# Two mixture-of-experts layers around a gated complex scan on 8 cores: layer-1 bias, gate and second-layer shift carried otherwise, reciprocal roots moved to GpSimd, mixing moved to VectorE

### What does this kernel compute?

```python
def ffn(x):                                   # used twice, E = 4 experts, D = 256, top 2
    scores = xf @ gate_W + gate_b
    weights = softmax(top_k(scores, 2))
    def expert(...):
        h = relu(layernorm(xf @ w1 + b1, g1, be1))
        return layernorm(h @ w2 + b2, g2, be2)
    return sum(weights * expert_out) + xf
def attn(x):                                  # a = a_real + i a_imag
    xn = x / norm(x) * gamma * sqrt(D)
    q, k, v, a, g = xn @ wq, xn @ wk, xn @ wv, xn @ wa, xn @ wg
    decay = sigmoid(abs(a)) * exp(i * angle(a))
    y = complex_scan(decay, k * v)
    return (q * real(y) * silu(g)) @ wo
x = x + 0.5 * ffn(layernorm(x))
x = x + attn(layernorm(x))
x = x + 0.5 * ffn(layernorm(x))
```

### What was edited?

- Layer 1 has no bias matmul. x is copied out of its transpose with 1 added, and the weights are centered with a column term besides the row means, so that b1 falls out of the same product. The column term comes from new matmuls (`first_sums`) in the set-up. The gate's four columns stand beside expert 2 in w1, so the gate is part of layer 1, which has now three PSUM tiles for a token tile (260, 256 and 512 columns) where it had two of 512.
- be2 is kept as three bf16 parts of 12 rows each, and the routing weights are split on GpSimd into three bf16 parts; the transpose of the weights and the shift are bf16 matmuls.
- All reciprocal roots (of x, of layer 1, of layer 2, of the scan's input) are an addition and a power on GpSimd, where ScalarE had a logarithm and an exponential.
- All mixing into x is `mix_on_vector`; seven of the calls had been on GpSimd.
- The angle: the sign of the real part goes into `im`, the phase is kept in quarter turns, and `half_turns` is gone.
- The order of calls on all engines, the banks, the order of the loads and the zero matmuls are new (158 in place of 189, counted where the calls of `warm` stand).

```diff
         def layer1(pe, r, n):
...
             for k in range(KT):
                 tok = slice(k * PT + j * P, k * PT + (j + 1) * P)
-                pe.matmul(bank[:], xT[r % 2][:, tok], w1[:, k, at], start=k == 0, stop=False, skip_group_check=True)
-            if r == 0:
-                pe.wait_ge(bias_loaded, 16 * 3)
-            pe.matmul(bank[:], ones[:], bias[:, 0, 2 * eh:2 * eh + 2, :].rearrange("r e f -> r (e f)"),
-                      start=False, stop=True, skip_group_check=True).then_inc(S["l1"], 1)
+                m = pe.matmul(bank_of("l1", r, n)[:, 0:end - first], xT[r % 2][:, tok], w1[:, k, first:end], start=k == 0,
+                              stop=k == KT - 1, skip_group_check=True)
+            m.then_inc(S["l1"], 1)
-        def gate_scores(pe, r):
...
         def shift(pe, r):
-                m = pe.matmul(bank_of("shift", r)[:, j * D:(j + 1) * D], wT[:, j * P:(j + 1) * P], be2s[:],
+                m = pe.matmul(bank_of("shift", r)[:, j * D:(j + 1) * D], wT[:, j * P:(j + 1) * P], be2x[:],
...
-        def rsqrt(act, r, v, t, scale, done, base):
-            act.activation(t, v, ACT.Ln, scale=scale, bias=eps[:]).then_inc(done, 1)
-            act.wait_ge(done, base + 1)
-            act.activation(r, t, ACT.Exp, scale=-0.5).then_inc(done, 1)
+        def rsqrt(pool, r, v, t, least, done, base):
+            pool.tensor_scalar(t, v, least, 0.0, ALU.add, ALU.add).then_inc(done, 1)
+            pool.wait_ge(done, base + 1)
+            pool.tensor_tensor(r, t, power[:, 0:r.shape[1]], ALU.pow).then_inc(done, 1)
...
+        def rstd_a(pool, r, j):
+            run = 2 * r + j
+            pool.wait_ge(S["sq"], run * E + E)
+            after(pool, S["norm23"], run * 2)
+            after(pool, S["norm01"], run * 2)
+            rsqrt(pool, r_a[:], ssq_a[:], ln_a[:], D * EPS, S["rstd"], 2 * run)
         def x_copy(act, r):
-            act.activation(xT[r % 2][:], bank_of("x", r)[:], ACT.Copy).then_inc(S["xT"], 1)
+            act.activation(xT[r % 2][:], bank_of("x", r)[:], ACT.Copy, bias=1.0).then_inc(S["xT"], 1)
...
-        def mix_on_pool(pool, r, j):
...
+        def split_weights(pool, r):
+            c = Chain(pool, S["wsplit"], N_SPLIT, r)
+            pool.wait_ge(S["route"], (r + 1) * N_ROUTE)
...
+            for i in range(3):
+                to = wsp[r % 2][:, :, :, i, :]
+                m = pool.tensor_scalar(to, (w if i == 0 else wrest[:]).unsqueeze(2).to_broadcast([P, 2, 3, E]), 1.0, 0.0,
+                                       ALU.mult, ALU.add)
+                if i < 2:
+                    c.link(m)
+                    c.link(pool.tensor_tensor(wrest[:], w if i == 0 else wrest[:], to[:, :, 0, :], ALU.subtract))
...
+        def first_sums(pe, t):
+            at = bank_of("prep", t)[:, 0:end - first]
+            pe.matmul(at, unit[:], c1[:, first:end], start=True, stop=False, skip_group_check=True)
+            for k in range(KT):
+                m = pe.matmul(at, part[:], w1[:, k, first:end], start=False, stop=k == KT - 1, skip_group_check=True)
...
         def left(dve, b):
-            dve.tensor_scalar(flip[b % 2], scan_bank("ar", b)[:], 0.0, -2.0 / math.pi, ALU.is_lt, ALU.mult).then_inc(A["flip"], 1)
+            dve.tensor_scalar(flip[b % 2], scan_bank("ar", b)[:], 0.0, 2.0, ALU.is_lt, ALU.mult).then_inc(A["flip"], 1)
         def copy_im(dve, b):
-            dve.tensor_copy(im[b % 2], scan_bank("ai", b)[:]).then_inc(A["im"], 1)
+            dve.scalar_tensor_tensor(im[b % 2], flip[b % 2], 1.0, scan_bank("ai", b)[:], ALU.subtract, ALU.mult)\
+               .then_inc(A["im"], 1)
         def phase(dve, b):
-            dve.wait_ge(half_done[b], 1)
...
-            c.link(dve.scalar_tensor_tensor(sqa[s], flip[s], 1.0 / math.pi, sqa[s], ALU.add, ALU.mult))
+            c.link(dve.tensor_scalar(sqa[s], sqa[s], -4.0 / math.pi, None, ALU.mult))
```

More of the change, by code:

```diff
@@ L83, in macaron_kernel @@
         tiny = sb("tiny", [P, 1])
-        eps = sb("eps", [P, 1])
-        eps2 = sb("eps2", [P, 1])
+        power = sb("power", [P, E])
         ones = sb("ones", [P, P], BF16)
+        ident16 = sb("ident16", [P, P], BF16)
+        part = sb("part", [P, P])
+        unit = sb("unit", [1, P])
         zeros = sb("zeros", [P, PT], BF16)
-        bias = sb("bias", [P, 2, E, D], BF16)
+        bias = sb("bias", [P, E, D], BF16)
         keep = sb("keep", [P, 1])
-        bmean = sb("bmean", [2 * E, 1])
+        bmean = sb("bmean", [4 * E, 1])
+        csum = sb("csum", [P, E])
+        shift1 = sb("shift1", [P, KT, E])
         wmeans = sb("wmeans", [P, 2, 2, KT * 2])
@@ L167, in macaron_kernel, with cols1 @@
         ratio_done = [sem(f"at_ratio_{b}") for b in range(BLOCKS)]
-        n2_done, den_done, half_done, back_done, forth_done = (
-            [sem(f"at_{n}{b}") for b in range(BLOCKS)] for n in ("n2_", "den_", "half_", "back_", "forth_"))
+        n2_done, den_done, back_done, forth_done = (
+            [sem(f"at_{n}{b}") for b in range(BLOCKS)] for n in ("n2_", "den_", "back_", "forth_"))
         block = ctx.enter_context(nc.Block())
         AT = {
[L173 to L177, removed]
[11 rows of a table removed]
-        }
+            "x": (0, 5, 5, 6, 7, 0),
+            "wtr": (5, 0, 3, 6, 1, 3),
+            "shift": (1, 2, 7, 4, 0, 2),
+            "rows": (0,),
+            "prep": (3, 5, 2),
[11 rows of a table added]
+        }
+        FIRST_TILES = ((2,), (3,), (0, 1))
+        TILE_COLS = ((0, D + E), (D + E, 2 * D + E), (2 * D + E, 4 * D + E))
+        SQUARED = (0, 1, 2, 4)
+        def cols1(t, e):
+            first = TILE_COLS[t][0] + FIRST_TILES[t].index(e) * D
+            return slice(first, first + D)
         def bank_of(what, r, n=None):
@@ L254, in x_transpose @@
             m.then_inc(S["xtr"], 1)
-        def gate_scores(pe, r):
-            if r == 0:
[L258 to L264, removed]
         def layer1(pe, r, n):
-            j, eh = n // 2, n % 2
+            j, t = divmod(n, 3)
             if n == 0:
@@ L314, in layer2 @@
             if r == 0:
-                pe.wait_ge(w_ready[1][eh], 2 * KT)
+                pe.wait_ge(w2_ready[eh], 2 * KT)
+                pe.wait_ge(bias_loaded, 16 * 3)
             bank = bank_of("l2", r, n)
-            pe.matmul(bank[:], ones[:], bias[:, 1, 2 * eh:2 * eh + 2, :].rearrange("r e f -> r (e f)"),
+            pe.matmul(bank[:], ones[:], bias[:, 2 * eh:2 * eh + 2, :].rearrange("r e f -> r (e f)"),
                       start=True, stop=False, skip_group_check=True)
@@ L347, in norm_x, with base_x, scores @@
                                   ALU.subtract, ALU.mult).then_inc(S["xf"], 1)
+        def base_x(dve, r):
+            xs = xp(pair_of(r))
             dve.wait_ge(S["xf"], 2 * r + 2)
             dve.scalar_tensor_tensor(xs, xf[:], 0.5, xs, ALU.mult, ALU.add).then_inc(S["base"], 1)
[L351 to L355, removed]
+        def scores(dve, r, j):
+            rc = route_chain(dve, r, j)
+            dve.wait_ge(S["sq"], 2 * E * r + E * j + 1)
+            copied = dve.tensor_copy(sc[:, j], bank_of("l1", r, 3 * j)[:, D:D + E])
+            if j == 0:
+                rc.done(copied)
+            else:
+                rc.link(copied)
         def compare(dve, r):
-            c = route_chain(dve, r, 1)
+            c = route_chain(dve, r, 2)
             if r == 0:
-                dve.wait_ge(consts, 9)
+                dve.wait_ge(consts, N_CONSTS)
             mine = sc[:].unsqueeze(3).to_broadcast([P, 2, E, E])
@@ new lines, in first_sums @@
+        def first_sums(pe, t):
+            first, end = TILE_COLS[t]
+            pe.wait_ge(consts, N_CONSTS)
+            pe.wait_ge(c1_loaded, 16 * 3)
+            pe.wait_ge(w1_loaded[t], 16 * (2 if t != 1 else 1))
+            at = bank_of("prep", t)[:, 0:end - first]
+            pe.matmul(at, unit[:], c1[:, first:end], start=True, stop=False, skip_group_check=True)
+            for k in range(KT):
+                m = pe.matmul(at, part[:], w1[:, k, first:end], start=False, stop=k == KT - 1, skip_group_check=True)
+            m.then_inc(w1_summed[t], 1)
@@ new lines, in first_means, with first_shift @@
+        def first_means(act, t, e):
+            act.wait_ge(w1_loaded[t], 16 * (2 if t != 1 else 1))
+            for k in range(KT):
+                act.activation(junk[:, 4 * k + e], w1[:, k, cols1(t, e)], ACT.Copy, scale=-1.0 / D,
+                               accum_out=wmeans[:, 0, e // 2, k * 2 + e % 2:k * 2 + e % 2 + 1]).then_inc(w1_means[t], 1)
+        def first_shift(dve, t):
+            c, n = Chain(dve, w1_shift[t], 2, 0), len(FIRST_TILES[t])
+            e0 = FIRST_TILES[t][0]
+            dve.wait_ge(w1_summed[t], 1)
+            sums = bank_of("prep", t)[:, 0:n * D].rearrange("p (e f) -> p e f", e=n)
+            c.link(dve.tensor_reduce(csum[:, e0:e0 + n], sums, AXX, ALU.add))
+            dve.wait_ge(w1_means[t], n * KT)
+            mean = wmeans[:, 0].rearrange("p h (k e) -> p k h e", k=KT)[:, :, e0 // 2, e0 % 2:e0 % 2 + n]
```

(148 more changed lines are left out.)

793 lines of the change are left out of this document (380 added, 413 removed), and 22 rows, old and new, of the table AT.

### Where does the old version spend its time?

One profiled execution on the slowest core, in us unless ns is written; L12 is line 12 of the kernel. 1 busy time (PEld: TensorE's weight loads), 2 busy tenths in 40 slices (PEclk: granted clock), 3 DMA queues, 4 the chain that ended last, 5 costly groups with the idle time before them and its releaser, 6 DMA issues.

```text
span 203.5 us, 3026 instructions; the slowest of 8 cores (199.0 to 203.5 us)
## 1 busy us (share of the span) xinstructions
PE 189.5 (93%) x922; PEld 138.7 (68%) x922; DVE 127.8 (63%) x315; ACT 149.9 (74%) x453; POOL 65.1 (32%) x89
## 2 busy tenths in 40 slices
PE   5999999999999999999989999969789898999990
PEld 3864558567985767888858888758564676566870
DVE  0677744354179575486895597997498546176085
ACT  2488995998677989999895959902389844879562
POOL 8800000001704402698556600901300700018800
PEclk9999999999999999999997999999999999999698
DMA  5659940000000000000000000000000000000001
GB/s 134 181 148 192 290 151 0 0 0 3 0 0 2 0 3 2 0 2 3 0 2 0 0 0 3 0 0 0 0 5 0 0 0 2 3 0 3 23 31 46
DMA packets 6631, 6.25 MB, mean 31 GB/s; under 512 B 1058, under 2 KB 6488, under 8 KB 6616
## 3 DMA queue, kind: packets, MB, share of 16 engines
q1 hardware_dynamic: 6504, 6.05, 11.0%
q10 hardware_dynamic: 16, 0.01, 0.1%
q0 software_dynamic: 96, 0.01, 0.0%
HBM read 5.53 MB, written 0.52 MB: 30 GB/s over the span
## 4 chain that ended last, share of the span: by engine, by line
PE 71%; DVE 11%; ACT 7%; issue 6%; POOL 3%; DVEq 0%; POOLq 0%; ACTq 0%
PE bank L322 19%; PE bank L276 17%; PE bank L556 9%; PE bank L234 6%; PE bank L306 5%; PE bank L294 3%; PE bank L317 2%; PE bank L279 2%; PE bank L583 2%; DVE kvb L654 2%; PE bank L262 2%; DVE kvc L654 2%; DVE phi L632 1%; PE bank L252 1%; DVE shared L412 1%
## 5 line engine op out<-in xcount | busy, mean ns | idle before, releaser
L322 PE MATMUL bank<-w,hT 128*128 128x256 f32 x192 | 46.1, 384 | 0.0
L276 PE MATMUL bank<-w,xT 128*128 128x512 f32 x96 | 45.5, 596 | 0.4 <-ACT w L853 0.4
L480 ACT ACTIVATE junk<-bank 128x256 bf16<-128x256 f32 x96 | 35.8, 384 | 11.2 <-PE bank L322 9.0
L322 PEld LDWEIGHTS bank<-w,hT 128*128 128x128 f32 x192 | 37.2, 194 | 6.4
L528 POOL TENSOR_TENSOR shared<-shared,alpha 128x256 f32<-128x256 f32 x7 | 4.3, 614 | 76.4 <-DVE shared L412 40.7
L276 PEld LDWEIGHTS bank<-w,xT 128*128 128x128 f32 x96 | 17.4, 190 | 15.7 <-issue 14.6
L234 PE MATMUL bank<-zeros 128*128 128x256 bf16 x189 | 24.2, 290 | 2.2 <-POOL zeros L937 2.2
L504 ACT ACTIVATE hT<-bank,cols 128x256 f32<-128x256 f32 x48 | 23.7, 569 | 2.9 <-PE bank L306 2.9
L412 DVE TENSOR_TENSOR shared<-bank,g2b 128x512 f32<-128x512 f32 x24 | 16.3, 686 | 14.8 <-ACT junk L480 14.5
L234 PEld LDWEIGHTS bank<-zeros 128*128 128x128 bf16 x189 | 19.6, 104 | 6.4 <-POOL zeros L937 2.2
L480 ACT ACTIVATION_READ_ACCUMULATOR junk<-bank 128x1 f32 x96 | 20.1, 209 | 0.0
(11 more groups left out here) (154 smaller groups left out, 335.6 us busy)
## 6 DMA issues: line engine op xcount, KB each, us to landing
w<-in_L_ffn_W SPq DMA_DIRECT2D x8, 256.0 KB, 4.8
x<-in_x SPq DMA_DIRECT2D x4, 256.0 KB, 7.1
g2b<-in_L_ffn_g SPq DMA_DIRECT2D x1, 512.0 KB, 8.9
out_x<-x SPq DMA_DIRECT2D x4, 128.0 KB, 1.7
w_ar<-in_L_attn_wa SPq DMA_DIRECT2D x1, 256.0 KB, 9.8
w_ai<-in_L_attn_wa SPq DMA_DIRECT2D x1, 256.0 KB, 9.2
w_k<-in_L_attn_wk SPq DMA_DIRECT2D x1, 256.0 KB, 8.7
w_v<-in_L_attn_wv SPq DMA_DIRECT2D x1, 256.0 KB, 8.2
```

What stands on the lines that cost most here:

```text
L276: pe.matmul(bank[:], xT[r % 2][:, tok], w1[:, k, at], start=k == 0, stop=False, skip_group_check=True)
L322: m = pe.matmul(bank[:, (e % 2) * D:(e % 2 + 1) * D], hT[r % 2][:, e, tok], w2[:, h, e * D:(e + 1) * D], start=False, stop=e % 2 == 1 and ...
L480: act.activation(junk[:, to + e, :], bank[:, e * D:(e + 1) * D], ACT.Square, accum_out=sums[:, e:e + 1]).then_inc(signal, 1)
```

### How fast was the old version?

| what | value |
|---|---|
| time, median of 3 (lowest, highest) | 205.05 us (203.53, 205.06) |
| the profiled execution: its time, span of its slowest core | 205.23 us, 203.5 us |
| spans of the 8 cores, granted TensorE clock | 199.0 to 203.5 us, 0.979 to 0.994 |
| busy over the span: TensorE, ScalarE, VectorE, GpSimd | 189.5, 149.9, 127.8, 65.1 us |
| TensorE busy in 25 to 100 us | 75.0 of 75 us |
| ScalarE, VectorE, GpSimd busy in 75 to 100 us | 24.1, 15.8, 16.0 of 25 us |
| TensorE's chain in order of time | layer 1 from 12.9 us, unbroken to 97.7 us; again from 163.7 to 198.5 us |
| between 97.7 and 163.7 us | the chain runs mostly through VectorE, ScalarE and GpSimd |
| zero matmuls of L234 | 189, 24.2 us busy |
| ScalarE table loads | 12, of 1.28 us each |

### Faster or slower?

Change in run time: +2.3%.

The changed kernel takes 209.45 us (median; 208.14 to 209.55) against 205.06 us (203.53 to 205.28) for the kernel before: 1.023 times, 95% interval 1.015 to 1.032. It is slower by about 4 us where 10 us less was forecast.

The account below looks back on a forecast made before the run. TensorE was taken to bound both mixture stages, with a chain of latencies in the scan between. 13 us off TensorE, less 1 set-up, 0.3 last root and 3 waits, plus 1 scan: about 10 us, so 195 us, 189 to 201 in 8 of 10.

Parts of the forecast that it names:

- 0.6 to 0.8 us for the addition and the power of a root on GpSimd: All 36 reciprocal roots: estimated from a small GpSimd operation of 0.39 us, plus two crossings, so each root comes a little later.
- 3 us in all for waits: Whole kernel: waits for reciprocal roots and the tightly packed ScalarE cost perhaps 3 us of the 13 us.
- The strongest way to the other side: GpSimd's power over 1.5 us stalls TensorE in each of 12 token tiles; end near 208 us; chance of slower 0.05.
- What left TensorE: Layer-1 bias 4.5 us, gate scores 3.5 us, f32 shift 5 us: together 13 us, nearly all on the path.
- That TensorE set the first mixture stage: Both mixture stages: TensorE sets the time, its chain unbroken 12.9 to 97.7 us, nearly so 163.7 to 198.5 us.
- The set-up: Ahead of layer 1: the column sums needed there make it begin about 1 us later.
- VectorE "has room": VectorE gains 28 mixing steps of 0.48 us, 13.6 us, in stages where it has room.
- 18 us off ScalarE: 36 logarithm-exponential pairs of 0.5 us leave, some 12 us in the first mixture stage; ScalarE should keep up with TensorE.
- The scan: Scan stage between the mixture stages: gains about 1 us from fewer small operations in its chain.

Follow-up runs that it names:

- run 4: Not a follow-up: fifth of the kernel's six runs (0 to 5), in the last mixture stage; its x transposes start at 145.9 us before, 147.4 after (core 0).
- run 5: Not a follow-up: last of the kernel's six runs (0 to 5), in the last mixture stage; its x transposes start at 167.1 us before, 170.3 after (core 0).

### Why was the prediction wrong?

**The main cause.** The changed kernel took 209.45 us where 195 us was forecast and the kernel before takes 205.06 us, mainly because the power on GpSimd takes 1.05 us for 128x4 values and 0.71 us for 128x2, where I had put 0.39 us for it. It stands in the middle of all 36 normalizations, and the matmuls wait for these. With the power alone replaced by a product of 0.19 to 0.24 us the kernel took 193.5 us in place of 209.45; with every power done twice 227.8 us; with 21 of the 36 roots back on ScalarE, as logarithm and exponential with values kept, 198.7 us, faster than the kernel before. One power more or less in each root moves the time by 16 to 18 us, in both directions (by 12.3 and 20.2 us on one and the same core). With the 21 roots put back, the two roots of layer 1 in the fifth of the six runs stayed on GpSimd, and that run's stretch was the one that did not get shorter (23.0 us in both).

**The step that failed: 0.6 to 0.8 us for the addition and the power of a root on GpSimd, and with it 3 us in all for waits.** The estimate came from a conversion of 8x256 values on GpSimd, 0.39 us, which has far more columns but another operation. An addition of 128x4 values on GpSimd did take 0.27 us, as small as I had put it; the power took four times that. The pair is 1.33 us against 0.50 us on ScalarE. From the last square to the scaling of layer 1 an undisturbed core waited 1.46 us, and 0.65 us with the short product. The 3 us for waits should have been about 12: so much shorter is the span of a core at full clock with the short product. With the range made from 3 us of waits, the time could not lie in it.

**The strongest way to the other side was the right one, with its bound set too high and its chance too low.** The prediction had a power of "over 1.5 us", every layer-1 result waiting for it and an end near 208 us, with a chance of 0.05 for slower. A power of 1.05 us was enough for 209.45 us. That the end came so near to 208 us is in part luck: the set-up and the mixing have a share in it that this way did not count.

**What left TensorE: right in kind, some of it kept.** The sum had 13 us of matmuls gone (bias of layer 1, gate, f32 shift). They are gone: a run's whole layer 1 with the gate is 7.2 us on a core at full clock, where layer 1, bias and gate took 8.7 us of steps before, and the shift went from 1.06 to 0.23 us, some 14 us over six runs. But taking the layer-1 bias alone from the kernel before, 5.2 us of matmuls, gave 2.9 us, and 3.7 us on a core at full clock: 3.1 of 3.5 us in the first mixture stage and 0.6 of 1.8 us in the last two runs. That TensorE set the first mixture stage was right; that it set the last one, and that nearly all of a matmul's time is on the path there, was not. With the short product the whole change gives 11.6 us against the kernel before. That this is near the 10 us of the forecast does not bear out its terms, since the set-up and the mixing cost more than I had for them.

**The set-up: mis-sized.** I had 1 us for the column sums. By the median of the eight cores layer 1 begins at 15.6 us in place of 12.2 us, and without the sums and the column term at 11.9 us; the median core then also ends 4.1 us earlier. The time with them left out was 204.0 us, 5.4 us less.

**VectorE "has room": not all through.** In 100 to 125 us it is busy for 23.6 of 25 us on an undisturbed core, where the mixing of blocks 2 and 3 meets the scan. With 21 of the 28 added mixing steps left out, 10 us of VectorE, the last scan block came 3.4 us earlier, the last stage was 2.1 us shorter and the time was 201.2 us. Mixing that GpSimd had done off the path became a chain ahead of the scan, and in the last stage eight steps in a row, 4.1 us, in front of a wait of TensorE of 2.3 us. VectorE's being full is not the whole of it: with the short product it was as busy in 100 to 125 us (23.5 of 25 us), and the kernel took 193.5 us.

**ScalarE: most of the relief was not needed.** The prediction took 18 us off ScalarE so that it could keep up with TensorE. With 21 of the 36 pairs given back to it, 10.5 us of work, TensorE was idle for 0.14 of 25 us (25 to 50 us) where it had been idle for 2.44 us in the changed kernel.

**The scan: no gain.** I had 1 us less there. From the last scan block to run 4's x it is 29.6 us before and 30.0 us after.

**The gains overlap.** 16 us for the power, 5.4 for the set-up and 8.2 for the mixing can't be added: each shortens the same chain, and in each of these profiles no core stood at 0.91 of the clock, as two did in the changed kernel's. One wait, TensorE's 2.3 us in the last stage, is under 1 us with the short product, with fewer mixing steps and with the 21 roots put back alike.

### What carries over to other kernels?

Moving a small operation off a full engine pays only if its latency on the new engine is known for that very operation: a function such as a power is not priced by an addition or a copy of the same shape, nor by one of more elements. Count how often the result stands between two stages and multiply the difference by that; this is an upper bound, as the 36 products were 27 us shorter in sum than the 36 powers and shortened the span of one and the same core by 12.3 us. Here a pair of 0.5 us on a busy ScalarE beat a pair of 1.33 us on a GpSimd that was busy for only 38% of the span. And when work leaves the bounding engine, ask what stands right behind it: of 5.2 us of matmuls 2.9 to 3.7 us came back, nearly all in one stage and a third in the other.

### What did the runs show of the hardware that was not expected?

**GpSimd's power grows with columns.** 0.71 us for 128x2 and 1.05 us for 128x4, against 0.19 to 0.24 us for products of these shapes (the roots of layer 2 are at 0.86 and 1.18 us in the mean). A second power right behind the first cost 1.02 and 0.69 us, so it is the operation and not a start-up.

**Two cores lost a fifth of their clock.** On core 4 of the kernel after TensorE had idle spells before the last scan block (busy for 3.23 of 5 us from 115 us on, granted clock 0.68), came back to 0.98, and stood at 0.81 to 0.82 from 125 us to the end, which is neither 1.2 nor 2.4 GHz but 0.81 of the latter (columns: stretch and its length, then busy time of TensorE, weight load, VectorE, ScalarE and GpSimd, then granted clock, DMA share, GB/s):

```profile
115.00:120.00 5.00, 3.23 (x10) 2.79 (x11) 4.24 (x11) 2.59 (x4) 0.80 (x2) 0.68 0.00 0
120.00:125.00 5.00, 5.00 (x25) 4.36 (x24) 4.79 (x10) 4.94 (x8) 0.00 (x0) 0.98 0.01 2
125.00:150.00 25.00, 24.64 (x144) 20.09 (x142) 19.11 (x34) 13.22 (x20) 9.43 (x8) 0.82 0.00 1
```

Layer 1 of run 4 took 8.72 us there and 7.18 us on core 0. From the last scan block to run 5's x core 4 took 56.7 us and core 0 took 53.0 us, most of the 4.7 us between their spans. In none of the profiles of the other kernels was a core's mean clock as low as 0.914; of the kernel without the column sums other executions had cores at 0.906 to 0.914. The Trainium skill, page "TensorE: Matmul & The Clock Gate", section "Seeing it yourself", states a current limit that takes a whole die to 13/16 (81.2%) of the clock when three of its cores run dense matmuls. The level agrees with the 0.81 here; the extent does not in this profile, since cores 6 and 7 of the same die kept a mean of 0.98, and in the kernel before all eight cores kept 0.979 to 0.994 with TensorE busy for 93% of the slowest one's span. The same section says that the limit depends on the data, so the run with the product, whose values changed, is not the one to judge the clock by: the run with 21 roots put back keeps the values, and no core of its profile was under 0.983. What decides which cores are taken was not settled. The kernel before also has a spread between its cores (199.0 to 203.5 us), so the clock explains little of the difference between the kernels.

**A wait in the last stage brought the lower clock on some cores.** Core 0 and core 1 of the kernel after both had TensorE stand for 2.32 us at the same place in the last stage. Core 0 kept a granted clock of 1.00 behind it. Core 1 fell to 0.52, which is the level of 1.2 GHz, and its next eight layer-2 matmuls took 2.77 us in place of 1.89 us (core 1, columns as above):

```profile
193.40:194.40 1.00, 1.00 (x5) 0.90 (x6) 1.00 (x2) 0.00 (x0) 0.00 (x0) 1.00 0.38 131
194.40:196.40 2.00, 2.00 (x7) 1.43 (x6) 1.73 (x6) 0.00 (x0) 0.00 (x0) 0.52 0.00 0
196.40:198.00 1.60, 1.60 (x5) 1.24 (x5) 1.06 (x2) 0.84 (x4) 0.59 (x2) 0.54 0.21 74
```

From run 5's x to the end core 0 took 32.6 us and cores 1, 2, 3, 6 and 7 took 34.3 to 34.4 us. With the short product, or with 21 roots put back, no core waits for more than 0.8 us there, and all eight take 29.6 to 29.8 us. What decides between core 0 and core 1 is not known.

**A load that came late by way of GpSimd's queue.** The last block of x stands behind the be2 parts in SyncE's queue, and these wait for the split on GpSimd, which has roots ahead of it. SyncE waited 20.0 us there, x was asked for at 36.85 us, and VectorE stood still for 4.33 us:

```profile
SPq L959 <- POOL cs L922: 20.0, 1, 20.0
```

```profile
36.85 0.47 SPq L934 DMA_DIRECT2D x<-in_x  x1
45.08 0.75 DVE L342 BATCH_NORM_STATS2 st_x<-x 128x6 f32<-128x256 f32 x2 [4.33 <-DMA x<-in_x]
```

TensorE's idle 1.79 us at 48.17 us follow on it in time. In the kernel before this block was asked for at 19.40 us. Loading x earlier with all else kept was not tried, so what it is worth stays open. With the short product it came as late (asked for at 36.41 us, VectorE still for 2.30 us), and TensorE was idle for no more than 0.16 us there, so in that kernel the late load held VectorE and not TensorE.
